# DLRM tower: eight looked-up tables, a ring of 12 mark chunks and another order of the first batch

### What is the reference?

```python
e = stack([tbl_f[ids[:, f]] for f in range(26)], axis=1)          # 2048 x 26 x 128
combined = concatenate([dense[:, None, :], e], axis=1)            # 2048 x 27 x 128
interactions = einsum('bnd,bmd->bnm', combined, combined)
z = concatenate([dense, interactions[:, TRIU_I, TRIU_J]], axis=1)
h = concatenate([z, dense], axis=1)
h = maximum(h @ W_top1 + b_top1, 0.0)                             # 607 -> 512
h = maximum(h @ W_top2 + b_top2, 0.0)                             # 512 -> 256
y = h @ W_top3                                                    # 256 -> 1
```

### What was edited?

The eighth smallest table (1250 rows) is looked up and no longer gathered: the last unit has two tables, its marks are 513 columns wide and no longer 258, and each slot gathers 18 tables. The marks lie in one ring of 12 chunks: a chunk may be written when the one 12 before it has been read. PE works through a unit by chunks, both tables of each, so that a chunk is let go as soon as it has been used. The marks of the units are made in other places. In the first batch the tables come in the order 0, 1, 3, 2 with no wait between them; ScalarE stores the looked-up indices, loads the indices of units 2 and 3 between its table copies, and waits for the weights only after the first batch. The raw indices move to the space of the network's buffers, so SP waits for them to be used before it loads weights.

```diff
-    SPLIT_ORDER = [0, 3, 1, 2]
+    SPLIT_ORDER = [0, 1, 3, 2]
+    RING = 12
+    PER_BATCH = sum(UC)
+    INDICES_FIRST = {1: 2, 2: 3}
-    MARKS_AFTER = [[[(1, 4, 8)], [], [], [(2, 0, 8)], [(3, 0, 10)]],
-                   [[], [(0, 0, 4)], [(0, 4, 8)], [], [(1, 0, 4)]]]
+    MARKS_AFTER = [[[(1, 4, 8)], [], [(2, 0, 4)], [(2, 4, 8)], [(3, 0, 4)]],
+                   [[(3, 4, 10)], [(0, 0, 4)], [(0, 4, 8)], [(1, 0, 4)], []]]
+    FIRST_MARKS_AFTER = [[[(0, 4, 8)], [(1, 0, 4)], [(1, 4, 8)], [(2, 0, 4)], [(2, 4, 8)]],
+                         [[(3, 0, 4)], [(3, 4, 10)], [], [], []]]
+    FIRST_SPLIT_AFTER = [[[0], [], [1], [3], []], [[2], [], [], [], []]]
+    def before_in_ring(at):
+        return (0, at - RING) if at >= RING else (1, at + (PER_BATCH - 1 - at) // RING * RING)
-        early = x_t[1][:, :].bitcast(i32)
+        early = mlp_store[:, :].bitcast(i32)
-        marks_store = [sb(f"marks{b}", [HR, UC[b] * max(PADDED)], fp32r) for b in range(BUFFERS)]
+        marks = sb("marks", [HR, RING, max(PADDED)], fp32r)
 # SP
-                if u == SPLIT_ORDER[0]:
-                    sp.wait_ge(hot_index_ready, 1)
-                    sp.dma_start(hot_scratch[:, 0:BATCHES * HOT * BATCH]..., hot_index[:, :])
-                    sp.dma_start(hot_scratch[:, BATCHES * HOT * BATCH:], hot_index[0:1, 0:TAIL])
-                    for b in range(BUFFERS):
-                        sp.wait_ge(wide_in[b], 16)
+            sp.wait_ge(index_step, 6)
+            sp.wait_ge(hot_step, 3)
             sp.dma_start(w_dense2, w_dense.rearrange("(a p) h -> p a h", a=2)).then_inc(weights_in, 16)
 # VectorE, make_marks
-                    if free and u % BUFFERS == 1:
-                        dve.wait_ge(marks_read, marked(i - (u < BUFFERS), (u - BUFFERS) % LOOKUPS + 1))
                 for c in range(c0, c1):
-                    if free and u % BUFFERS == 0:
-                        dve.wait_ge(marks_read, marked(i - (u < BUFFERS), (u - BUFFERS) % LOOKUPS) + c + 1)
                     at = marked(0, u) + c
-                    nc.vector.tensor_scalar(marks[u][:, c, :], wide[u % BUFFERS][:, :, 0:THIRD[u]],
+                    back, of = before_in_ring(at)
+                    if not (first and back):
+                        dve.wait_ge(marks_read, marked(i - back, 0) + of + 1)
+                    nc.vector.tensor_scalar(marks[:, at % RING, 0:PADDED[u]], wide[u % BUFFERS][:, :, 0:THIRD[u]],
                                             row_number[:, at:at + 1], None, ALU.is_equal).then_inc(marks_ready, 1)
 # VectorE, take_batch
-                        if first and t == 0 and q == 0:
-                            split_tables(3)
-                        if first and t == 0 and q == 1:
-                            make_marks(0, 1, 0, UC[1], free=False)
-                        if first and t == 0 and q == 2:
-                            split_tables(1)
-                        if first and t == 0 and q == 3:
-                            split_tables(2)
+                        if first:
+                            for u, c0, c1 in FIRST_MARKS_AFTER[t][q]:
+                                make_marks(0, u, c0, c1, first=True)
+                            for u in FIRST_SPLIT_AFTER[t][q]:
+                                split_tables(u)
-                        if t == 0 and q == TAKE_DENSE_AFTER:
+                        if t == 0 and q == TAKE_DENSE_AFTER + first:
                             take_dense(i, first)
-            make_marks(0, 0, 0, UC[0], free=False)
-            split_tables(0)
+            make_marks(0, 0, 0, 4, first=True)
 # TensorE, lookup
-                for k, h in enumerate(UNITS[u]):
-                    for c in range(UC[u]):
+                for c in range(UC[u]):
+                    pe.wait_ge(marks_ready, marked(i, u) + c + 1)
+                    for k, h in enumerate(UNITS[u]):
...
-                        if h == UNITS[u][-1]:
-                            last.then_inc(marks_read, 1)
+                    last.then_inc(marks_read, 1)
 # ScalarE
+            act.wait_ge(hot_index_ready, 1)
+            act.dma_start(hot_scratch[:, 0:BATCHES * HOT * BATCH]..., hot_index[:, :])
+            act.dma_start(hot_scratch[:, BATCHES * HOT * BATCH:], hot_index[0:1, 0:TAIL])
             act.wait_ge(hot_index_out, 32)
-            load_indices(0, 0)
-            load_indices(0, 1)
-            for h in [h for u in SPLIT_ORDER for h in UNITS[u]]:
-                act.wait_ge(hot_in[h], 16)
-                nc.scalar.copy(hot_hi[:, COLS[h]:COLS[h + 1]], hot_raw[h]).then_inc(hot_hi_ready, 1)
-            act.wait_ge(weights_in, 64)
+            for u in range(BUFFERS):
+                load_indices(0, u)
+            for k, v in enumerate(SPLIT_ORDER):
+                for h in UNITS[v]:
+                    act.wait_ge(hot_in[h], 16)
+                    nc.scalar.copy(hot_hi[:, COLS[h]:COLS[h + 1]], hot_raw[h]).then_inc(hot_hi_ready, 1)
+                if k in INDICES_FIRST:
+                    load_indices(0, INDICES_FIRST[k])
             slot(0, 0, products=False, mlp=False)
             act.wait_ge(hot_lo_ready, HOT)
             slot(0, 1, mlp=False)
+            act.wait_ge(weights_in, 64)
             slot(1, 0)
 # kernel
-    hot = sorted(range(TABLES), key=lambda f: sizes[f])[:7]
+    hot = sorted(range(TABLES), key=lambda f: sizes[f])[:8]
```

More of the change, by code:

```diff
@@ L73, in dlrm_tower @@
     PADDED = [THIRDS * third for third in THIRD]
-    assert PAIR_N <= HALF and CHUNKS == 5 and LOOKUPS == 4 and UC == [8, 8, 8, 10]
+    assert PAIR_N <= HALF and CHUNKS == 5 and LOOKUPS == 4 and UC == [8, 8, 8, 10] and HOT == 8
     assert max(table.shape[0] for table in hot_tables) <= 2048
@@ L91, in marked @@
     def marked(i, u):
-        return i * sum(UC) + sum(UC[:u])
+        return i * PER_BATCH + sum(UC[:u])
+    def before_in_ring(at):
+        return (0, at - RING) if at >= RING else (1, at + (PER_BATCH - 1 - at) // RING * RING)
     out_v = out.rearrange("b o -> o b")
@@ L117, in dlrm_tower @@
         IDS = SLOTS * BATCHES * GATHERED
-        early = x_t[1][:, :].bitcast(i32)
[L119 to L122, removed]
         LATE = UNITS[-1][0]
         hot_raw = [prod_store[0:HR, COLS[h]:COLS[h + 1]] for h in range(LATE)]
-        behind = 2 * (IDS + GATHERED + BATCH) + 2 - COLS[LATE]
-        hot_raw += [x_t[1][0:HR, behind + COLS[h]:behind + COLS[h + 1]] for h in range(LATE, HOT)]
+        hot_raw += [x_t[1][0:HR, COLS[h] - COLS[LATE]:COLS[h + 1] - COLS[LATE]] for h in range(LATE, HOT)]
         hot_index = sb("hot_index", [BATCHES * HOT, BATCH], fp16)
-        row_of = early[0:HR, behind + COLS[HOT]:behind + COLS[HOT] + sum(UC)]
         row_number = sb("row_number", [HR, sum(UC)])
         wide = [sb(f"wide{b}", [HR, THIRDS, max(THIRD) + 2], fp16) for b in range(BUFFERS)]
-        marks_store = [sb(f"marks{b}", [HR, UC[b] * max(PADDED)], fp32r) for b in range(BUFFERS)]
-        marks = [marks_store[u % BUFFERS][:, 0:UC[u] * PADDED[u]].rearrange("p (c x) -> p c x", c=UC[u])
-                 for u in range(LOOKUPS)]
+        marks = sb("marks", [HR, RING, max(PADDED)], fp32r)
         dense_new = sb("dense_new", [D, BATCH])
@@ L141, in dlrm_tower @@
         mlp_store = sb("mlp_store", [P, KP * BATCH + (C1 + C2) * BATCH + BATCH])
+        early = mlp_store[:, :].bitcast(i32)
+        raw_ids = early[:, 0:IDS + 2 * GATHERED]
+        wrap = early[:, IDS + 2 * GATHERED:2 * (IDS + GATHERED)]
+        behind = 2 * (IDS + GATHERED)
+        hot_raw_ids = early[0:BATCHES * HOT, behind:behind + BATCH + 2]
+        wrap_hot = early[0:BATCHES * HOT, behind + BATCH + 2:behind + 2 * BATCH + 2]
+        row_of = early[0:HR, behind + 2 * BATCH + 2:behind + 2 * BATCH + 2 + PER_BATCH]
         pairs = mlp_store[0:PAIR_K, 0:KP * BATCH].rearrange("p (k b) -> p k b", k=KP)
@@ L357, in _, with make_marks @@
             dve.wait_ge(hot_step, 3)
-            def make_marks(i, u, c0, c1, free=True):
+            def make_marks(i, u, c0, c1, first=False):
                 if c0 == 0:
                     dve.wait_ge(wide_in[u % BUFFERS], (i * (LOOKUPS // BUFFERS) + u // BUFFERS + 1) * 16)
-                    if free and u % BUFFERS == 1:
-                        dve.wait_ge(marks_read, marked(i - (u < BUFFERS), (u - BUFFERS) % LOOKUPS + 1))
                 for c in range(c0, c1):
-                    if free and u % BUFFERS == 0:
-                        dve.wait_ge(marks_read, marked(i - (u < BUFFERS), (u - BUFFERS) % LOOKUPS) + c + 1)
                     at = marked(0, u) + c
-                    nc.vector.tensor_scalar(marks[u][:, c, :], wide[u % BUFFERS][:, :, 0:THIRD[u]],
+                    back, of = before_in_ring(at)
+                    if not (first and back):
+                        dve.wait_ge(marks_read, marked(i - back, 0) + of + 1)
+                    nc.vector.tensor_scalar(marks[:, at % RING, 0:PADDED[u]], wide[u % BUFFERS][:, :, 0:THIRD[u]],
```

(35 more changed lines are left out.)

### What did one profiled run look like?

The page is one execution under the profiler, slowest core; times in us unless marked ns, Lnnn a source line. Parts: engine busy times, 40 slices in busy tenths (PEclk is TensorE's granted clock), DMA queues, the critical chain, the costliest instruction groups (busy, mean ns, idle before and its releaser), DMA issues.

```text
span 438.0 us, 7961 instructions
## 1 busy us (share of the span) xinstructions
PE 353.8 (81%) x2800; PEld 331.2 (76%) x2800; DVE 272.7 (62%) x446; ACT 179.3 (41%) x280; POOL 295.0 (67%) x314
## 2 busy tenths in 40 slices
PE   0234549977799699996999789979899799978997
PEld 0134539967799699896889679979889688978976
DVE  3179259989836874858645983688385774594110
ACT  0211114821546227541736154623654173615833
POOL 5787713777777777777777777777777777777000
PEclk9998858998999889998999999999999899989999
DMA  3448422264313742255224632374226531462040
GB/s 121 106 142 229 166 44 42 67 147 100 66 50 76 151 97 59 66 130 120 62 54 98 151 73 54 69 160 93 55 60 139 112 65 50 105 148 55 7 112 5
DMA packets 56559, 40.58 MB, mean 93 GB/s; under 512 B 46222, under 2 KB 50302, under 8 KB 56542
## 3 DMA queue, kind: packets, MB, share of 16 engines
q0 software_dynamic: 9728, 19.94, 20.7%
q1 hardware_dynamic: 34654, 16.82, 14.2%
q10 hardware_dynamic: 12160, 3.59, 3.9%
HBM read 33.16 MB, written 7.17 MB: 92 GB/s over the span
## 4 chain that ended last, share of the span: by engine, by line
POOL 32%; PE 22%; DMA 16%; issue 15%; DVE 7%; SPq 4%; ACT 2%; POOLq 1%; DVEq 0%; ACTq 0%
POOL x L305 32%; DVE marks L371 6%; DMA x<-tbl,index_now 6%; PE ps_g L490 6%; DMA small_sb<-small 4%; PE ps_h L542 4%; PE ps_g L508 4%; PE ps_t L477 3%; DMA wide<-hot_scratch 2%; PE ps_h L577 2%; DMA hot_scratch<-hot_index 2%; SPq L253 1%; ACT prod_store L638 1%; PE ps_h L585 1%; DMA scratch<-prod_store 1%
## 5 line engine op out<-in xcount | busy, mean ns | idle before, releaser
L305 POOL DMA_INDIRECT x<-tbl,index_now x304 | 294.0, 967 | 109.7 <-issue 103.4
L371 DVE TENSOR_SCALAR marks<-wide,row_number 125x513 fp32r<-125x513 f16 (+1 forms) x272 | 159.2, 655 | 20.6 <-DMA wide<-hot_scratch 20.6
L414 DVE COPY x_t<-ps_t 128x512 f32<-128x512 f32 (+1 forms) x80 | 90.1, 1131 | 98.0 <-PE ps_t L477 97.9
L508 PE MATMUL ps_g<-marks,hot_hi 125*128 125x256 f32 x464 | 130.0, 314 | 17.4 <-DVE marks L371 11.4
L508 PE MATMUL ps_g<-marks,hot_lo 125*128 125x256 f32 x464 | 124.9, 303 | 0.0
L508 PEld LDWEIGHTS ps_g<-marks,hot_hi 125*128 125x128 f32 x464 | 99.3, 214 | 18.9 <-issue 17.9
L638 ACT COPY prod_store<-ps_g 108x432 f32<-108x432 f32 x128 | 102.6, 930 | 21.7 <-PE ps_g L490 21.5
L490 PE MATMUL ps_g<-x_t 128*108 128x108 f32 x1024 | 103.1, 259 | 2.2 <-ACT x_t L684 1.3
L490 PEld LDWEIGHTS ps_g<-x_t 128*108 128x108 f32 x1024 | 99.9, 175 | 4.0 <-ACT x_t L684 2.2
L477 PE MATMUL ps_t<-ident,x 128*128 128x128 f32 x304 | 51.7, 295 | 61.3 <-DMA x<-tbl,index_now 49.3
L508 PEld LDWEIGHTS ps_g<-marks,hot_lo 125*128 125x128 f32 x464 | 99.0, 213 | 0.0
(11 more groups left out here) (67 smaller groups left out, 149.5 us busy)
## 6 DMA issues: line engine op xcount, KB each, us to landing
scratch<-prod_store SPq DMA_DIRECT2D x32, 175.5 KB
x<-tbl,index_now POOLq DMA_INDIRECT x304, 2.6
wide<-hot_scratch ACTq DMA_DIRECT2D x24, 125.2 KB
prod_store<-tbl SPq DMA_DIRECT2D x6, 500.0 KB
mlp_store<-scratch SPq DMA_DIRECT2D x24, 117.0 KB
scratch<-prod_store SPq DMA_DIRECT2D x32, 42.2 KB
dense_new<-dense SPq DMA_DIRECT2D x8, 128.0 KB
mlp_store<-w_pair SPq DMA_DIRECT2D x1, 702.0 KB
```

The costliest lines, as they stand in the source:

```text
L305: pool.indirect_dma_start(out=x[t][:, n, :], out_offset=None, in_=tables[n], in_offset=bass.IndirectOffsetOnAxis(ap=index_now[t][:, n:n + ...
L371: nc.vector.tensor_scalar(marks[u][:, c, :], wide[u % BUFFERS][:, :, 0:THIRD[u]], row_number[:, at:at + 1], None, ALU.is_equal).then_inc(m ...
L414: nc.vector.tensor_copy(x_t[t][:, :].rearrange("p (b n) -> p n b", n=N)[:, 1 + fs.start:1 + fs.stop, :], bank[:, 0:len(fs), :]).then_inc(x ...
L508: last = nc.tensor.matmul(bank[:, k * BATCH:(k + 1) * BATCH], part[:, at:at + D], marks[u][:, c, k * BATCH:(k + 1) * BATCH], start=(c == 0 ...
```

### How fast was the old version?

| | before |
|---|---|
| median of the runs | 439.23 us |
| profiled execution, its own time | 439.84 us |
| its span in the trace | 438.0 us |
| PE busy | 353.8 us (81%) |
| DVE busy | 272.7 us (62%) |
| POOL busy | 295.0 us (67%), x304 gathers |
| ACT busy | 179.3 us (41%) |
| mean granted clock | 0.949 |

### Did it help?

Slower: a run takes 2.4% more time than it did.

The changed kernel takes 449.63 us (median of 4 runs, 449.33 to 450.93) beside 439.45 us for the kernel before in the same job: a ratio of 1.0238, 95% interval 1.0219 to 1.0256. It is 10 us slower. The profiled execution spans 447.1 us (before 438.0), at a mean granted clock of 0.977 (before 0.949).

What follows compares the result with a forecast made beforehand. The prediction took GpSimd to bound the kernel's steady stage before the change, with PE nearly as full, and the ring to couple PE and VectorE after it. Sum: 439.2 - 5 (steady) - 6 (start) = 428 us, range 415 to 439.

Steps and rivals of the forecast that it cites:

- the start: Up to the second batch: the chain's 18.88 us wait behind the weights goes; about 6 us of it comes back.
- the eighth table: Per batch: GpSimd 2.5 us less, PE 2.4 more, VectorE 2.7 more; at the start more VectorE work, not priced separately.
- the steady stage: Six batch periods: the ring couples VectorE and PE; 46.8 us a batch, 0.8 less than before, 5 us in sum.
- the two terms as written: Steady batch: 21.5 us until lookup 3 ends, then about 25 us of PE's own work to the next lookup 0.
- GpSimd's resumption: At the start: GpSimd resumes at 71.42 us, the chain standing 18.88 us behind the weights; that wait was to go.
- The strongest way to the other side: Steady stage: ring stalls lower PE's clock, period 48.7 us, 6.5 us added, start's gain eaten, 440.5 us; slower 0.14.

### Why was the prediction wrong?

The forecast was 428 us and faster; measured were 449.63 us, 2.4% slower. The main cause is the start: it was forecast 6 us shorter, and the first layer 1 began at 135.3 us in place of 121.4, 13.9 us later, while the steady stage gained the 5.0 us forecast for it. Two things lengthened the start by about as much each: the eighth table (9.2 us) and the removal of SyncE's wait for the first index rows (8.6 us). The rest of the new order took 4.0 us off.

- **The steady stage** was predicted at 46.8 us a batch, 0.8 less than before, 5 us in sum, because the ring of 12 makes VectorE stand still after its first copy until lookup 0. Measured: 46.84 us and 5.0 us. The mechanism was tested: with the marks that wait there made two chunks later (and SyncE's wait put back) the period was 45.8 us, and the kernel 8.1 us faster than with that wait alone. VectorE's idle time of 6.2 us before those marks went with it. That the figure fits to 0.1 us is partly luck. From lookup 0's start to lookup 3's end the prediction had 21.5 us, and 20.8 were measured; from there to the next lookup 0 it had about 25, and 26.0 were measured. The two errors nearly cancel (and the two terms as written make 46.5, not 46.8).
- **The start** was predicted 6 us shorter, since ScalarE no longer waits for the weights. This is the step that failed: it put the removal of a second wait at nothing, and the eighth table's share had no price of its own (below). In the kernel before, SyncE held the other tables until the index rows of units 0 and 1 had landed. These rows are small (125 KB each), but nothing can be marked without them. In the changed kernel they were issued from 12.63 us, amid all eight tables and with the weights behind, and the marks that need them began at 34.9 and 53.3 us; the chain of waits has one transfer of 40.34 us. With that wait alone put back the transfer took 6.11 us, layer 1 began 8.6 us earlier and the kernel took 441.47 us, 8.2 less. With the weights held back too it took 437.80. The kernel before without its wait lost 2.3 us only, since VectorE had 16.6 us of idle time there that took in most of the delay, 7.6 of them behind the wait for the weights. So the wait whose removal was counted as a gain had hidden part of the price of the other.
- **GpSimd's resumption** was where the predicted gain was read from: it resumed at 71.42 us in the kernel before, and was to do so earlier. In the changed kernel it stood idle 21.0 us for the next indices, which VectorE hands over only behind the first batch's marks, and resumed at 72.79 us. But an earlier resumption alone didn't help either. With SyncE's wait put back GpSimd resumed at 64.51 us, 6.9 us before the 71.42, and the first layer 1 still began 5.3 us later than in the kernel before. On the chain of that run no gather stands from 54.5 us to layer 1, only VectorE's marks, splits and copies and PE's work between them. The prediction named this work of VectorE's, but gave it no price.
- **The eighth table** was taken as 2.7 us more VectorE work a batch against 2.5 us less for GpSimd, with an unpriced share of the start. Its cost at the start is 9.2 us (first layer 1 at 117.4 against 126.6 us with SyncE's wait; 126.3 against 135.3, 9.0 us, without). Its gain is small in this order of marks: with seven tables GpSimd's pace (47.9 us a batch late in the run) sets the steady stage, but PE first works off the gathers that are ahead, at 44.4 and 45.5 us a batch, and six periods take 281.5 us against 281.2 with eight. With seven tables and nothing else altered the changed kernel takes 441.92 us, with SyncE's wait as well 430.95. Part of the gain was hidden by the ring, though: with eight tables and the waiting marks made later six periods took 274.5 us, 7.0 less than with seven tables and the marks as they were. Seven tables with the later marks weren't tried.
- **The sum of the start**: 121.4 us before, 4.0 less by the new order with SyncE's wait kept and seven tables (117.4), 9.2 more by the eighth table (126.6), 8.6 more by the missing wait (135.3). Taken the other way round the wait costs 8.9 us and the table 9.0, so the two hardly depend on each other. Beside these 17.9 us the reordering of the first batch gained 4.0, where about 6 were expected with the eighth table's share taken off already.
- **The strongest way to the other side** was given as lower clock and a longer period, with 440.5 us. In the steady stage, from 121 to 407 us, the granted clock rose, from 0.96 to 1.00, and the period fell. Within the start it was lower from 60 to 80 us (0.67 against 0.79) and higher from 40 to 60 us (0.87 against 0.70); what that made of the start isn't settled. The price of that way doesn't add up either: from 46.8 to 48.7 us over six periods is 11.4 us and not 6.5, so 428 + 11.4 + 6 = 445.4 us.

How the eighth table's 9.2 us split in time can be read from the two runs with SyncE's wait. The rows of unit 2 landed 4.0 us later (54.5 against 50.5), VectorE's table splits and marks up to the handing over of the first indices took 1.1 us more, those of the next slot 1.5 more, and the first slots of batch 1 up to layer 1 took 2.6 more. What each of these would be worth alone isn't settled.

### What carries over to other kernels?

A wait that holds bulk transfers back is part of the design of a start: before it is removed, look at which small transfer stands behind it in the chain, and price that transfer with the bulk in flight. Work moved off the engine that sets the steady pace gains little until the lead that this engine has built up is used up, and while another wait sets nearly the same pace; its set-up cost is paid at once. When a diff removes two waits, price each with the other gone. And an engine that resumes earlier shortens a start only if the work that ends last there waits for it.

### What did the hardware show?

A small transfer beside bulk ones was held up far more than the DMA busy share suggests. From 10 to 30 us the kernel after has a DMA share of 0.45 and some 158 GB/s, and yet the two index transfers were in flight from 12.96 us on, unit 1's until 53.3 (windows: us, engines' busy time, PEclk, DMA share, GB/s):

```profile
10.00:20.00 10.00, 1.50 (x6) 1.13 (x7) 0.00 (x0) 3.27 (x3) 7.56 (x9) 1.00 0.45 159
20.00:30.00 10.00, 0.70 (x4) 0.30 (x2) 0.00 (x0) 2.09 (x2) 7.56 (x9) 1.00 0.45 158
30.00:40.00 10.00, 1.09 (x4) 0.72 (x4) 5.07 (x8) 0.00 (x0) 7.56 (x9) 1.00 0.80 208
```

The share goes to 0.80 only from 30 us on; the transfers of 125 partitions, tables and index rows, were the bulk before that, and weights of 128 partitions were issued from 24.34 us. From 10 to 30 us the packets of SyncE's queue took 25.6% of 16 engines' time and those of ScalarE's 2.3%, together as much as 4.5 engines; the gathers took 16.9%. The Trainium skill, page "DMA: Bandwidth & Descriptors", section "Why a DMA increments its semaphore by 16 and not by 1", says that a transfer is spread over the largest number of engines up to 16 that divides the slowest dimension of both its sides. For 125 rows that would be 5 of 16 engines, an estimate by that page; the 4.5 measured fit five nearly full engines, with the gathers beside them. The same page, section "Queues, rings and completion order", has each engine turn between the queues by packets of several descriptors, so that a transfer from ScalarE's queue shares these engines with SyncE's tables. The trace has such turns: from 13 to 30 us ScalarE's queue moved 310 packets and SyncE's 399, though only 0.11 MB against 1.68, so a packet of index rows (about 350 bytes, one run of 171 two-byte numbers and not several, other than on the page) came through nearly as often as one of a table (4.2 KB). The 6.1 us against 21 to 40 us fit both, but no view here shows the engines one by one, and no run changed the shape of a transfer.
